# Graph layer with gathered neighbour rows: two column-copied tiles per block instead of one, group sums added in PSUM by TensorE, and one one-hot instruction per block

## The chip, the cores and the metric

The kernel runs on one core of one Trainium2 chip. The metric is device microseconds (us) of one execution, lower is better. In the profile PE is TensorE (PEld its weight loads), DVE is VectorE, ACT is ScalarE, POOL is GpSimd and SP the engine that only issues DMAs.

## The reference

A graph has 12,500 nodes of 128 features and 212,500 edges that are sorted by destination. Each edge makes a message from its source node's row and its own 128 features; the messages of a node are averaged, and the node is updated with a layer norm and a residual, and normalised once more.

```
msg_in = jnp.concatenate([x[src], edge_attr], axis=-1)
msg = jax.nn.relu(msg_in @ W_msg + b_msg)
summed = jax.ops.segment_sum(msg, dst, num_segments=n)
counts = jax.ops.segment_sum(jnp.ones((msg.shape[0],), x.dtype), dst, num_segments=n)
mean_msg = summed / jnp.maximum(counts, 1.0)[:, None]
h = jnp.concatenate([x, mean_msg], axis=-1) @ W_upd + b_upd
h = (h - mu) * jax.lax.rsqrt(var + LN_EPS) * gamma + beta
x = _layernorm(x + jax.nn.relu(h + x), axis=-1)
```

## The kernel before, in words

**Setup (about the first 60 us).** The product x @ W_msg[:128] + b_msg is made for all nodes and stored in DRAM as `y_rows`, one row of 128 values for each node. The transposed x stays in SBUF as the first half of the tensor `acc`; the second half of `acc` is free space, from which smaller buffers are carved (so the trace calls all of them `acc`).

**Blocks.** The edges are cut into NB = 104 blocks of 2048 edges: 16 tiles of 128 edges, in 4 groups of 4 tiles. Blocks go in order, `half` 0 and 1 by turns; blocks 6 to 101 run in a hardware loop (`Fori`) of 24 turns whose body holds 4 blocks (`QUADS`, `QUAD`). GpSimd has no loop: all its gathers are written out.

For every group of a block the engines do this, each in its own order and tied by semaphores:

- GpSimd gathers rows of `y_rows` by the source index, one indirect DMA (L520) for each tile of 128 edges, into a ring `rows` of 8 groups (`gather_block`, L524). It may run two blocks ahead: a ring slot is free when its earlier content was added (`added`).
- TensorE multiplies the edge features with the lower half of W_msg into the PSUM bank `zp` of the group (`edge_products`, L622).
- VectorE adds the gathered rows to it and writes `msg` (L1035), ScalarE applies ReLU (L447).
- VectorE makes a one-hot of the edges' places within a window of 48 nodes (`make_onehot`, L859, once for each group). TensorE multiplies it with the messages and with ones (`window_sums`, L630 and L634), and so has sums and counts of 48 nodes in a PSUM bank.
- VectorE adds these 96 columns to a ring of four segments in SBUF at a place that it reads into a register (`accumulate`, L872; the registers come four at a time from `bases_of`, once per block).

**The last tile of a block goes another way.** From block 6 on the 16th tile isn't gathered. Instead its 128 source columns of the resident transposed x are copied one by one into `turned_x`, and TensorE multiplies them with the upper half of W_msg (L624). Such a copy is 128 partitions x 4 bytes. It is issued with its source address in a register. In block b the lists of block b + 1 are worked on: after each group's ReLU, ScalarE loads 16 addresses into 16 registers with one instruction (`register_values`, L298) and makes 16 copies (L436); VectorE does the same after each add (L1000). Four groups with 16 + 16 copies make 128. The bias goes with the rows of `rows`, which hold `bias_msg` in that tile's place.

**Node update.** In block b the 120 nodes of tile b - 2 are finished (`update_tile`): `first` (group 1) rolls the overlap of one segment onto the next (L923); `second` (group 2) takes the products of TensorE (L653 to L655) and ends in the moments (L941 to L914); ScalarE takes a square root (L424); `third` (group 3) normalises, applies ReLU and makes the second moments (L920 to L914, with a memset L968 that clears the segment); ScalarE takes the second root; `fourth` (group 3) writes the result (L920, L980). SP stores it.

The order on VectorE within group s is: one-hot(s); `first` in group 1; wait for the product, for the gathered rows; add; load of 16 registers; 16 copies; accumulate the sum of the group before; `second` or `third` and `fourth`.

Of the kernel before, what the change touches and what calls it, by code (L numbers as in the profile page):

```python
# [45 lines left out]
COLUMN_TILE = TILES - 1  # L46
DVE_COLUMNS = 64
ACT_COLUMNS = P - DVE_COLUMNS
# [26 lines left out]
def graph_layer(nc, xT, x_rows, edgesT, src_tiles, dst_tiles, dst_rows, w_msg, b_msg, w_upd, b_upd, gamma, beta,  # L75
# [8 lines left out]
    SEG = NT + WINDOW  # L84
    assert (NB - 2 - LISTED) % QUAD == 0 and LISTED % 2 == 0
# [6 lines left out]
    columns_dram = nc.dram_tensor("columns_of_blocks", [NB, P], I32).ap()  # L92

    with ExitStack() as ctx:
# [11 lines left out]
        onehot = sb("onehot", [P, GROUPS, GROUP, WINDOW])  # L106
# [55 lines left out]

        ring = carve(2 * SEGMENTS * SEG).rearrange("p (a n) -> p a n", a=2)
        turned_x = carve(2 * P).rearrange("p (a n) -> p a n", a=2)
        turned_at = [2 * SEGMENTS * SEG + half * P for half in range(2)]
        column_f = carve(NB)
        column_i = carve(P).bitcast(I32)
        column_at = carve(2 * P).bitcast(I32).rearrange("p (a n) -> p a n", a=2)
        places = carve(1 + GROUPS * NB).bitcast(I32)
        y_out = acc[:, 1, COLS - STAGED:COLS].rearrange("p (k n) -> p k n", k=YRING)  # L170
# [21 lines left out]
        hp = banks[:, 6:8, :]  # L192

# [18 lines left out]
        acc_zeroed = sem("acc_zeroed")  # L212
# [20 lines left out]
        acc_done = sem("acc_done")  # L233
# [32 lines left out]
        STEPS = 13  # L266
# [20 lines left out]
        def segment(t):  # L287

            return slice(t % SEGMENTS * SEG, t % SEGMENTS * SEG + SEG)

        def products_of(half):
            return [(hp[0:NT, half, 0:F], hp[0:NT, half, F:2 * F], hp[0:NT, half, 2 * F:2 * F + 1])]

        def products_of_last():
            return [(hp[0:NT, 0, t * F:(t + 1) * F], hp[0:NT, 1, t * F:(t + 1) * F],
                     hp[0:NT, 0, REST * F + t:REST * F + t + 1]) for t in range(REST)]
# [18 lines left out]
        def _(sp):  # L315
# [27 lines left out]
            def fetch(i, half, stores=True, lists=True):  # L343

                b = block_of(i, half)

                sp.wait_ge(z_ready, GROUPS * (b - 2) + GROUPS)
                sp.dma_start(edge_buf[:, half, :], edgesT[bass.ds(b, 1), :, :].rearrange("a p n -> p (a n)"))\
                  .then_inc(edges_in[half], 16)
                if stores:  # L350

                    sp.wait_ge(upd_step, STEPS * (b - 3))
                    node_store(sp, b - 4, half, out_stored[half])
                node_load(sp, b - 2, half, node_in[half])
                if lists:

                    sp.wait_ge(dve_columns, GROUPS * (b - LISTED) + 1)
                    sp.wait_ge(act_columns, GROUPS * (b - LISTED) + 1)
                    column_list(b + 1, 1 - half)
# [6 lines left out]
            fetch(2, 1, lists=False)  # L366
            sp.wait_ge(columns_out, 16)
            column_list(LISTED, 0)
            with sp.Fori(0, QUADS) as k:
                for q in range(QUAD):  # L370
                    fetch(LISTED // 2 + 2 * k + q // 2, q % 2)
            fetch(NB // 2 - 1, 0, lists=False)
# [34 lines left out]
        def _(act):  # L407
# [5 lines left out]
            def zero(columns):  # L413
                act.activation(columns, zeros[:, :].to_broadcast([P, columns.shape[1]]), ACT.Copy).then_inc(acc_zeroed, 1)

# [11 lines left out]
            def columns(i, half, s):  # L427

                slot = 1 - half
                each = ACT_COLUMNS // GROUPS  # L430
                at = DVE_COLUMNS + s * each
                values = register_values(mybir.EngineType.Activation, column_at[0:1, slot, at:at + each],
                                         COLUMN_BASE, COLUMN_BASE + 4 * (n_nodes - 1))
                for e, value in enumerate(values):
                    to = turned_at[slot] + at + e + COLS
# [4 lines left out]
            def relu(i, half, updates=True, ahead=False):  # L440
                b = block_of(i, half)
                if ahead:
# [11 lines left out]
            zero(ring[:, :, :].rearrange("p a n -> p (a n)"))  # L454
# [27 lines left out]
            relu(1, 0)  # L482
            relu(1, 1)
            relu(2, 0)
            act.nop().then_inc(act_columns, 1)
            relu(2, 1, ahead=True)
            with act.Fori(0, QUADS) as k:
                for q in range(QUAD):
                    relu(LISTED // 2 + 2 * k + q // 2, q % 2, ahead=True)
            relu(NB // 2 - 1, 0)  # L490
            relu(NB // 2 - 1, 1)
# [18 lines left out]
        def _(pool):  # L510
# [77 lines left out]
        def _(pe):  # L588
# [24 lines left out]
            def edge_products(s, edges, early=None, turned=None):  # L613


                for j in range(GROUP):
                    tile = GROUP * s + j
                    x_cols = early_turned[early][:, j * P:(j + 1) * P] if early is not None else None
                    if turned is not None and tile == COLUMN_TILE:
                        x_cols = turned  # L620
# [17 lines left out]
            def sum_group(group, s, first=False):  # L638

                bank = s % 2  # L640
                pe.wait_ge(relu_done, group + 1)
                pe.wait_ge(onehot_ready, group + 1)
                if not first:

                    pe.wait_ge(acc_done, group - 1)
                window_sums(sums[:, bank, 0:WINDOW], sums[:, bank, WINDOW:2 * WINDOW], s, onehot[:, s, :, :])\
                    .then_inc(sums_ready, 1)
# [10 lines left out]
            def update_tile(n, half, seg, landed_at):  # L658
                pe.wait_ge(node_in[half], landed_at)
                update(n, products_of(half), lambda _: xT_buf[:, half, :],  # L660
                       lambda _: ring[:, 0, seg.start:seg.start + NT], lambda _: ring[:, 1, seg.start:seg.start + NT])
# [21 lines left out]

            for group in range(GROUPS, EARLY):
                turn(group)
                if group in (5, 7):
                    sum_group((group - 5) // 2, (group - 5) // 2, first=True)
            sum_group(2, 2)

            def run_block(i, half, early=False, updates=True, turned=False, seg=None):  # L690
                b = block_of(i, half)
                for s in range(GROUPS):
# [7 lines left out]
                    if turned and s == GROUPS - 1:  # L700

                        pe.wait_ge(dve_columns, GROUPS * (b - LISTED + 1) + 1)
                        pe.wait_ge(act_columns, GROUPS * (b - LISTED + 1) + 1)
                    edge_products(s, edge_buf[:, half, :], early=group if early else None,
                                  turned=turned_x[:, half, :] if turned else None).then_inc(z_ready, 1)
                    sum_group(group - 1, (s - 1) % GROUPS)
                    if s == 2 and updates:
                        if early:
                            pe.wait_ge(consts_in, 16 * 4)
                        update_tile(b - LAG, half, seg, 32 * i)  # L710

            run_block(0, 1, early=True, updates=False)
            run_block(1, 0, early=True, seg=segment(0))
            run_block(1, 1, seg=segment(1))
            pe.wait_ge(column_f_made, 1)
            pe.matmul(hp[0:NB, 0, 0:P], column_f, ident[:, :], start=True, stop=True,
                      skip_group_check=True).then_inc(columns_turned, 1)
            run_block(2, 0, seg=segment(2))
            run_block(2, 1, seg=segment(3))
            with pe.Fori(0, QUADS) as k:  # L720
                for q in range(QUAD):
                    run_block(LISTED // 2 + 2 * k + q // 2, q % 2, turned=True, seg=segment(LISTED + q - LAG))
            run_block(NB // 2 - 1, 0, turned=True, seg=segment(NB - 2 - LAG))
            run_block(NB // 2 - 1, 1, seg=segment(NB - 1 - LAG))
            sum_group(NS - 1, GROUPS - 1)
            t0 = NB - LAG
            update(UPDATES - 1, products_of_last(), lambda t: x_all[:, (t0 + t) * NT:(t0 + t + 1) * NT],
                   lambda t: ring[:, 0, segment(t0 + t).start:segment(t0 + t).start + NT],
                   lambda t: ring[:, 1, segment(t0 + t).start:segment(t0 + t).start + NT])

            broken = pe.value_load(violation[0:1, 0:1], min_val=0, max_val=1)
            with pe.If(broken != 0):
# [16 lines left out]
                with pe.Fori(0, NTILES) as t:  # L749
                    pe.wait_ge(g_node_in, 32 * (t + 1))  # L750
                    update(t + UPDATES, products_of(0), lambda _: xT_buf[:, 0, :],
# [6 lines left out]
        def _(dve):  # L758
# [46 lines left out]
            prepared(dve.tensor_scalar(first_at[:, :], first_seg[:, :], float(SEG), None, ALU.mult))  # L805

            prepared(dve.tensor_scalar(past[0:NB, :], late[0:NB, :], float(-NT), None, ALU.is_le))
# [5 lines left out]
            prepared(dve.scalar_tensor_tensor(far[0:NB, :], past[0:NB, :], float(WINDOW), late[0:NB, :],  # L813
                                              ALU.mult, ALU.subtract))
            prepared(dve.scalar_tensor_tensor(far[0:NB, :], over[0:NB, :], float(-SEGMENTS * SEG), far[0:NB, :],
                                              ALU.mult, ALU.add))
            prepared(dve.tensor_scalar(far[0:NB, :], far[0:NB, :], first_at[0:NB, 0:1], 0.0, ALU.add, ALU.max))
            prepared(dve.tensor_scalar(found_at[0:NB, :], far[0:NB, :], float(SEGMENTS * SEG - WINDOW), None, ALU.min))
# [29 lines left out]
            dve.wait_ge(places_in, 16)  # L848
# [5 lines left out]
            def make_onehot(i, half, s, first=False):  # L854
# [340 lines left out]
```

## Time and profile before

| what | value |
|---|---|
| median of three runs | 2006.28 us (2003.12 to 2012.57) |
| the profiled execution, its own time | 2006.81 us |
| its span in the trace | 2005.0 us |
| busy: PE, PEld | 80%, 77% |
| busy: POOL, DVE, ACT | 75%, 70%, 47% |
| mean granted TensorE clock | 0.612 of full |

Busy shares are averages over the span. "issue" in a view is idle time in which the engine waited for nothing that the profile shows; register loads, waits and branches belong there, as they are not counted as busy. A timeline row gives the start of an instruction (or of a run of equal ones), how long it or the run took, and in brackets how long the engine was idle before it.

### The profile page before, as it was taken

The numbers are of one execution on the slowest core, as the hardware profiler recorded it, in microseconds if no ns is written. First come the engines' busy times: TensorE is split into PE (matmuls) and PEld (weight loads), VectorE is DVE, ScalarE is ACT, GpSimd is POOL, SyncE is SP. The second block draws the span as 40 slices with busy tenths as digits, with TensorE's granted clock in tenths as the row PEclk, the third lists the DMA queues.
The fourth block names the chain that finished last, engine by engine and source line by source line (L and its number), as shares of the span: only waits on it lengthen the run. The fifth ranks groups of instructions, "written<-read, shape, count | busy, mean of one in ns | idle before, by whom it ended". The sixth has DMA issues, their size and how long they took to land.

```text
span 2005.0 us, 45381 instructions
## 1 busy us (share of the span) xinstructions
PE 1594.3 (80%) x9490; PEld 1549.3 (77%) x9490; DVE 1396.6 (70%) x9280; ACT 946.0 (47%) x6845; POOL 1501.9 (75%) x1575
## 2 busy tenths in 40 slices
PE   6989767777879777878878779878777887788776
PEld 5879767777878777878878779777777877788776
DVE  4467777767767667767767767667667667767674
ACT  1235555445455454454445444545545544545541
POOL 7777777777777777777777777777777777777773
PEclk8965677766555666555556655556666556556565
DMA  9744344434434334344344344343343343343341
GB/s 295 237 140 124 107 127 126 124 106 127 125 106 127 120 109 126 108 123 126 105 126 124 105 128 122 106 127 123 106 128 122 107 127 109 122 127 115 114 123 42
DMA packets 127598, 250.11 MB, mean 125 GB/s; under 512 B 46056, under 2 KB 85282, under 8 KB 113890
## 3 DMA queue, kind: packets, MB, share of 16 engines
q1 hardware_dynamic: 75337, 141.59, 21.3%
q0 software_dynamic: 50048, 102.60, 19.0%
q10 hardware_dynamic: 1921, 3.43, 0.6%
q14 instruction: 280, 2.29, 0.4%
q8 instruction: 12, 0.20, 0.0%
HBM read 234.43 MB, written 13.06 MB: 123 GB/s over the span
## 4 chain that ended last, share of the span: by engine, by line
POOL 72%; issue 23%; PE 2%; DVE 1%; DMA 1%; ACT 0%; POOLq 0%; SPq 0%; DVEq 0%
POOL rows L520 72%; PE banks L598 1%; DMA acc<-xT 1%; DVE acc L772 0%; DMA y_rows<-acc 0%; PE banks L624 0%; PE banks L622 0%; DMA rows<-y_rows,src_idx 0%; PE banks L609 0%; DVE most L788 0%; DVE least L786 0%; PE banks L653 0%; PE banks L630 0%; ACT rows L419 0%; DVE stats L909 0%
## 5 line engine op out<-in xcount | busy, mean ns | idle before, releaser
L520 POOL DMA_INDIRECT rows<-y_rows,src_idx x1468 | 1406.6, 958 | 447.7 <-issue 447.7
L630 PEld LDWEIGHTS banks<-onehot,msg 128*128 128x128 f32 x3328 | 667.4, 297 | 416.4 <-issue 273.7
L630 PE MATMUL banks<-onehot,msg 128*128 128x48 f32 x3328 | 684.0, 372 | 374.4 <-ACT msg L447 367.6
L622 PE MATMUL banks<-wm,edge_buf 128*128 128x128 f32 x3328 | 756.0, 397 | 0.0
L436 ACT ACTIVATE acc<-acc 128x4 uint8 x6208 | 633.4, 190 | 218.6 <-issue 215.6
L622 PEld LDWEIGHTS banks<-wm,edge_buf 128*128 128x128 f32 x3328 | 659.9, 293 | 0.0
L1000 DVE COPY acc<-acc 128x4 uint8 x6208 | 505.3, 197 | 183.6 <-issue 183.4
L447 ACT ACTIVATE msg<-msg 128x512 f32<-128x512 f32 x416 | 258.9, 622 | 278.0 <-DVE msg L1035 243.4
L1035 DVE TENSOR_TENSOR msg<-banks,rows 128x512 f32<-128x512 f32 x404 | 277.3, 686 | 149.8 <-DMA rows<-y_rows,src_idx 126.6
L424 ACT ACTIVATE stdev<-moments,eps 120x1 f32<-120x1 f32 (+1 forms) x206 | 60.7, 294 | 511.3 <-DVE moments L914 508.1
L859 DVE TENSOR_TENSOR onehot<-iota_f,dst_rel 128x192 f32<-128x192 f32 x416 | 146.4, 352 | 109.9 <-issue 106.1
L634 PEld LDWEIGHTS banks<-onehot,ones 128*128 128x128 bf16 x1664 | 161.1, 150 | 0.0
L634 PE MATMUL banks<-onehot,ones 128*128 128x48 bf16 x1664 | 138.3, 211 | 0.0
L872 DVE TENSOR_TENSOR acc<-acc,banks 128x96 f32 x416 | 103.5, 249 | 19.2 <-PE banks L634 16.2
L653 PE MATMUL banks<-wu,xT_buf 128*120 128x128 f32 x204 | 77.4, 483 | 0.0
L654 PE MATMUL banks<-wu,acc 128*120 128x128 f32 x210 | 66.3, 420 | 0.0
L909 DVE BATCH_NORM_STATS2 stats<-hid 120x6 f32<-120x128 f32 x204 | 60.0, 294 | 7.1
L520 POOL DMA_INDIRECT rows<-y_rows,first_idx x48 | 47.6, 992 | 14.9 <-issue 14.9
L920 DVE RECIPROCAL rstd<-stdev 120x1 f32<-120x1 f32 (+1 forms) x206 | 32.6, 158 | 37.3 <-ACT stdev L424 36.9
L624 PE MATMUL banks<-wm,acc 128*128 128x128 f32 x194 | 56.6, 391 | 0.0
L654 PEld LDWEIGHTS banks<-wu,acc 128*120 128x120 f32 x210 | 56.1, 322 | 0.0
L655 PEld LDWEIGHTS banks<-ident,acc 128*120 128x120 f32 x210 | 56.1, 322 | 0.0
(90 smaller groups left out, 721.4 us busy)
## 6 DMA issues: line engine op xcount, KB each, us to landing
edge_buf<-edgesT SPq DMA_DIRECT2D x104, 1024.0 KB
rows<-y_rows,src_idx POOLq DMA_INDIRECT x1468
acc<-xT SPq DMA_DIRECT2D x25, 256.0 KB, 6.5
y_rows<-acc SPq DMA_DIRECT2D x25, 256.0 KB, 5.2
xT_buf<-xT SPq DMA_DIRECT2D x102, 60.0 KB
x_buf<-x_rows SPq DMA_DIRECT2D x102, 60.0 KB
out<-out_buf SPq DMA_DIRECT2D x102, 60.0 KB
acc<-columns_of_blocks SPq DMA_DIRECT2D x97, 0.5 KB
```

The source lines that it names most:

```text
L436: ins = act.activation(x_bytes[:, 4 * to:4 * to + 4], x_bytes[:, bass.ds(value - COLUMN_BASE, 4)], ACT.Copy)
L447: act.activation(msg[:, s, :], msg[:, s, :], ACT.Relu).then_inc(relu_done, 1)
L520: pool.indirect_dma_start(into[:, j * F:(j + 1) * F], None, table, bass.IndirectOffsetOnAxis(ap=indices[:, tile:tile + 1].bitcast(U32), ax ...
L622: last = pe.matmul(z, edges[:, tile * P:(tile + 1) * P], wm[:, 1, :], start=True, stop=x_cols is None)
L630: pe.matmul(bank_sum, msg[:, s, j * F:(j + 1) * F], hot[:, j, :], start=(first and j == 0), stop=(final and j == GROUP - 1), skip_group_ch ...
L634: last = pe.matmul(bank_count, ones[:, :], hot[:, j, :].bitcast(BF16)[:, 1::2], start=(first and j == 0), stop=(final and j == GROUP - 1), ...
L653: pe.matmul(own, x_t(t), wu[:, 0, :], start=True, stop=True, skip_group_check=True)
L654: pe.matmul(summed, total(t), wu[:, 1, :], start=True, stop=True, skip_group_check=True)
L859: dve.tensor_tensor(onehot[:, s, :, :], iota_f[:, 0:WINDOW].unsqueeze(1).to_broadcast([P, GROUP, WINDOW]), dst_rel[:, b, s, :].unsqueeze(2 ...
L872: dve.tensor_tensor(ring[:, :, bass.ds(base, WINDOW)], ring[:, :, bass.ds(base, WINDOW)], sums[:, s % 2, 0:2 * WINDOW].rearrange("p (a w) ...
L1000: ins = dve.tensor_copy(x_bytes[:, 4 * to:4 * to + 4], x_bytes[:, bass.ds(value - COLUMN_BASE, 4)])
L1035: dve.tensor_tensor(msg[:, s, :], zp[:, s, :], rows[:, slot, :], ALU.add).then_inc(added[slot], 1)
```

## The change

It changes four things.

1. The last two tiles of a block go by column copies: 256 copies per block instead of 128, and 14 gathers per block on GpSimd instead of 15. The copies are split 112 on VectorE and 144 on ScalarE, for each group in two chunks of 14 and two of 18. A chunk's registers are loaded right after the copies of the chunk before; the first chunk of a block is loaded ahead of the first add or ReLU.
2. TensorE adds a group's sums and counts to one of four PSUM banks at a column that it takes from a register (`start=False`). VectorE's `accumulate` is gone; TensorE loads the four places of a block's groups itself. A bank is cleared by VectorE (`zero_segments`), and counts are made for 32 partitions instead of 128. In group 1 ScalarE copies the finished bank to SBUF (`copy_segment`) after its copies, and VectorE waits for that (`seg_copied`) before `first` in group 2, ahead of the add of group 2. The node update's products use that same bank.
3. One one-hot instruction of 16 x 48 columns per block, double buffered, instead of four of 4 x 48.
4. `fourth` of a node tile moves from group 3 to group 0 of the next block.

```diff
+COLUMN_TILES = 2
+DVE_CHUNKS = (14, 14)
+ACT_CHUNKS = (18, 18)
...
 def relu(i, half, ...):
     if ahead:
-        act.wait_ge(columns_in[1 - half], 16 * (i + half - LISTED // 2 + 1))
+        values = load_columns(slot, at, ACT_CHUNKS[0])
     for s in range(GROUPS):
+        if s == GROUPS - 1 and listed:
+            act.wait_ge(columns_in[half], 16 * (i + 2 - LISTED // 2))
         act.wait_ge(added[GROUPS * half + s], i + 1)
         act.activation(msg[:, s, :], msg[:, s, :], ACT.Relu).then_inc(relu_done, 1)
+        if ahead:
+            for k, many in enumerate(ACT_CHUNKS):
+                copy_columns(slot, at, values)
+                at += many
+                if k + 1 < len(ACT_CHUNKS) or s + 1 < GROUPS:
+                    values = load_columns(slot, at, ACT_CHUNKS[(k + 1) % len(ACT_CHUNKS)])
+        if s == 1 and updates:
+            copy_segment(i, half, bank, before)
         if s >= 2 and updates:
             square_root(b - LAG, s - 2)
-        if ahead:
-            columns(i, half, s)
...
+def copy_segment(i, half, bank, before):
+    act.wait_ge(sums_ready, GROUPS * b)
+    act.activation(seg_sums[:, half, :, :].rearrange("p a n -> p (a n)"), banks[:, bank, 0:2 * SEG], ACT.Copy)\
+       .then_inc(seg_copied, 1)
...
-                        tiles = min(tiles, GROUP - 1)
+                        tiles = min(tiles, GROUP - COLUMN_TILES)
...
 def sum_group(...):
-    window_sums(sums[:, bank, 0:WINDOW], sums[:, bank, WINDOW:2 * WINDOW], s, onehot[:, s, :, :])\
+    for j in range(GROUP):
+        pe.matmul(seg_places[:, bass.ds(place, WINDOW)], msg[:, s, j * F:(j + 1) * F],
+                  onehot[:, half, GROUP * s + j, :], start=False, stop=(j == GROUP - 1), skip_group_check=True)
+    for j in range(GROUP):
+        last = pe.matmul(seg_places[0:COUNTED, bass.ds(place + SEG, WINDOW)], ones[:, 0:COUNTED],
+                         onehot[:, half, GROUP * s + j, :].bitcast(BF16)[:, 1::2],
+                         start=False, stop=(j == GROUP - 1), skip_group_check=True)
...
 def run_block(i, half, ...):   # vector
+    make_onehot(i, half)
+    if ahead:
+        values = load_columns(slot_next, at, DVE_CHUNKS[0])
     for s in range(GROUPS):
-        make_onehot(i, half, s)
-        if s == 1 and updates:
-            dve.wait_ge(acc_done, GROUPS * b)
+        if s == 2 and updates:
             first()
+        dve.wait_ge(sums_ready, GROUPS * (b - 1) + s + 1)
         dve.wait_ge(z_ready, group + 1)
         dve.tensor_tensor(msg[:, s, :], zp[:, s, :], rows[:, slot, :], ALU.add).then_inc(added[slot], 1)
         if ahead:
-            columns(i, half, s)
-        accumulate(group - 1, (s - 1) % GROUPS, bases[s])
+            for k, many in enumerate(DVE_CHUNKS):
+                copy_columns(slot_next, at, values)
+                at += many
+                if k + 1 < len(DVE_CHUNKS) or s + 1 < GROUPS:
+                    values = load_columns(slot_next, at, DVE_CHUNKS[(k + 1) % len(DVE_CHUNKS)])
+        if s == 0 and updates and before:
+            fourth(out_stored[1 - half], 16 * (i + half - 2))
```

The first place where the order moves is ScalarE, from group 0 to group 2 of one block in the loop. TENSOR_LOAD is the instruction that fills the registers, ISA and REGISTER_ALU rows compute what a wait compares with, `acc` is `turned_x`. Before:

```order
L443 ISA
L447 ACTIVATE msg<-msg 128x512
L299 TENSOR_LOAD acc
L436 ACTIVATE acc<-acc 128x4 x16
L447 ACTIVATE msg<-msg 128x512
L299 TENSOR_LOAD acc
L436 ACTIVATE acc<-acc 128x4 x16
L447 ACTIVATE msg<-msg 128x512
L423 ISA
L424 ACTIVATE stdev<-moments,eps 120x1
```

And now, from the first copies of group 0 on:

```order
L436 ACTIVATE acc<-acc 128x4 x18
L304 TENSOR_LOAD acc
L436 ACTIVATE acc<-acc 128x4 x18
L304 TENSOR_LOAD acc
L460 ACTIVATE msg<-msg 128x512
L436 ACTIVATE acc<-acc 128x4 x18
L304 TENSOR_LOAD acc
L436 ACTIVATE acc<-acc 128x4 x18
L304 TENSOR_LOAD acc
L443 ISA
L445 ISA
L446 ACTIVATE acc<-banks 128x336
```

Each group now has two register loads and 36 copies, every load stands behind copies and not behind a ReLU, and the copy of the PSUM bank (L446) stands behind all of them.

The second place is VectorE, the start of a block in the loop, up to the add of group 0 and, before, its copies. Before:

```order
L299 TENSOR_LOAD acc
L858 ISA
L859 ISA
L859 TENSOR_TENSOR onehot<-iota_f,dst_rel 128x192
L1018 REGISTER_ALU
L1028 ISA
L1031 REGISTER_ALU
L1035 TENSOR_TENSOR msg<-banks,rows 128x512
L299 TENSOR_LOAD acc
L1000 COPY acc<-acc 128x4 x16
```

And now:

```order
L898 TENSOR_TENSOR acc<-iota_f,dst_rel 128x768
L304 TENSOR_LOAD acc
L1040 REGISTER_ALU
L1041 ISA
L1051 ISA
L1055 TENSOR_TENSOR msg<-banks,rows 128x512
```

The one-hot is four times as wide and stands once in a block, and the load ahead of the add is one of 14 source addresses instead of four places.

The third place is VectorE again, group 1 up to the `first` of the node update (L923 before, L1008 now; the add is L1035 before). Before:

```order
L859 TENSOR_TENSOR onehot<-iota_f,dst_rel 128x192
L923 TENSOR_TENSOR acc<-acc 128x2x48
L1018 REGISTER_ALU
L1035 TENSOR_TENSOR msg<-banks,rows 128x512
L299 TENSOR_LOAD acc
L1000 COPY acc<-acc 128x4 x16
```

And now, up to the add of group 2:

```order
L1055 TENSOR_TENSOR msg<-banks,rows 128x512
L1004 COPY acc<-acc 128x4 x14
L304 TENSOR_LOAD acc
L1004 COPY acc<-acc 128x4 x14
L304 TENSOR_LOAD acc
L1008 TENSOR_TENSOR acc<-acc 128x2x48
L1040 REGISTER_ALU
L1041 REGISTER_ALU
L1055 TENSOR_TENSOR msg<-banks,rows 128x512
```

`first` has moved from ahead of the add of group 1 to ahead of that of group 2; eight loads per block replace five, and each but the block's first stands behind copies.

## Rows read from the trace of the kernel before

**Rows 1.** The page, part 1: busy time, share and instructions of each engine.
```profile
PE 1594.3 (80%) x9490; PEld 1549.3 (77%) x9490; DVE 1396.6 (70%) x9280; ACT 946.0 (47%) x6845; POOL 1501.9 (75%) x1575
```
**Rows 2.** The page, part 4: the chain that ended last, by engine.
```profile
POOL 72%; issue 23%; PE 2%; DVE 1%; DMA 1%; ACT 0%; POOLq 0%; SPq 0%; DVEq 0%
```
**Rows 3.** The groups by line: busy, mean ns of one, idle before, releaser.
```profile
L520 POOL DMA_INDIRECT rows<-y_rows,src_idx x1468 | 1406.6, 958 | 447.7 <-issue 447.7
L436 ACT ACTIVATE acc<-acc 128x4 uint8 x6208 | 633.4, 190 | 218.6 <-issue 215.6
L1000 DVE COPY acc<-acc 128x4 uint8 x6208 | 505.3, 197 | 183.6 <-issue 183.4
L859 DVE TENSOR_TENSOR onehot<-iota_f,dst_rel 128x192 f32<-128x192 f32 x416 | 146.4, 352 | 109.9 <-issue 106.1
...
L419 ACT ACTIVATE rows<-banks 128x512 f32<-128x512 f32 x5 | 3.0, 598 | 39.7 <-PE banks L609 39.7
...
L414 ACT ACTIVATE acc<-zeros 128x1344 f32<-128x1344 f32 x1 | 1.3, 1322 | 0.0
```
**Rows 4.** The timeline of ScalarE: start us, us, engine, line, operation, count, idle before.
```profile
1005.59 0.29 ACT L424 ACTIVATE stdev<-moments,eps 120x1 f32<-120x1 f32 x1 [1.87 <-DVE moments L914]
1006.67 1.64 ACT L436 ACTIVATE acc<-acc 128x4 uint8 x16 [0.78 <-issue]
1008.21 0.61 ACT L447 ACTIVATE msg<-msg 128x512 f32<-128x512 f32 x1
1008.95 1.63 ACT L436 ACTIVATE acc<-acc 128x4 uint8 x16
1010.82 0.63 ACT L447 ACTIVATE msg<-msg 128x512 f32<-128x512 f32 x1 [0.24 <-DVE msg L1035]
1011.88 1.63 ACT L436 ACTIVATE acc<-acc 128x4 uint8 x16 [0.44 <-issue]
```
**Rows 5.** The timeline of VectorE: third, fourth, one-hot, adds and copies, `first`, `second`.
```profile
1003.48 0.15 DVE L920 RECIPROCAL rstd<-stdev 120x1 f32<-120x1 f32 x1
...
1005.38 0.18 DVE L914 BATCH_NORM_AGGREGATE moments<-stats 120x2 f32<-120x6 f32 x1
...
1006.12 0.35 DVE L980 TENSOR_SCALAR out_buf<-hid,moments,rstd 120x128 f32<-120x128 f32 x1
1006.88 0.36 DVE L859 TENSOR_TENSOR onehot<-iota_f,dst_rel 128x192 f32<-128x192 f32 x1 [0.42 <-issue]
...
1009.94 0.25 DVE L923 TENSOR_TENSOR acc<-acc 128x96 f32<-128x96 f32 x1
1010.11 0.68 DVE L1035 TENSOR_TENSOR msg<-banks,rows 128x512 f32<-128x512 f32 x1
1011.18 1.25 DVE L1000 COPY acc<-acc 128x4 uint8 x16 [0.39 <-issue]
...
1018.15 0.28 DVE L941 TENSOR_TENSOR xbeta<-x_buf,beta_b 120x128 f32<-120x128 f32 x1
...
1019.71 0.18 DVE L914 BATCH_NORM_AGGREGATE moments<-stats 120x2 f32<-120x6 f32 x1
```
**Rows 6.** The timeline of VectorE where its loop turns (once in four blocks).
```profile
1043.67 0.35 DVE L980 TENSOR_SCALAR out_buf<-hid,moments,rstd 120x128 f32<-120x128 f32 x1
1047.72 0.41 DVE L859 TENSOR_TENSOR onehot<-iota_f,dst_rel 128x192 f32<-128x192 f32 x1 [3.71 <-issue]
```
**Rows 7.** The waits, longest first: engine, line, waited for, total us, times, longest us.
```profile
ACT stdev L424 <- DVE moments L914: 508.1, 204, 8.2
...
ACT msg L447 <- DVE msg L1035: 243.4, 191, 4.4
...
DVE msg L1035 <- DMA rows<-y_rows,src_idx: 126.6, 71, 3.9
```
**Rows 8.** Busy us in 100 us of the loop: PE, PEld, DVE, ACT, POOL; clock, DMA share, GB/s.
```profile
1000.00:1100.00 100.00, 80.04 (x470) 77.77 (x469) 71.52 (x492) 49.56 (x368) 75.91 (x80) 0.60 0.41 125
```

More of the change, by code:

```diff
@@ L285, in block_of, with products_of, seg_bank @@
             return 2 * i + half
[L287 to L296, printed above, removed]
+        def products_of(bank):
+            return [(banks[0:NT, bank, 0:F], banks[0:NT, bank, F:2 * F], banks[0:NT, bank, 2 * F:2 * F + 1])]
+        def seg_bank(t):
+            return 4 + t % SEGMENTS
         def register_values(eng, ap, least, most):
@@ L715, in _ @@
             pe.wait_ge(column_f_made, 1)
[L716 to L719, printed above, removed]
+            for c in range(COLUMN_TILES):
+                last = pe.matmul(banks[0:NB, c, 0:P], column_f[:, c, :], ident[:, :], start=True, stop=True,
+                                 skip_group_check=True)
@@ L725, in _ @@
[L725 to L729, printed above, removed]
+                    run_block(LISTED // 2 + 2 * k + q // 2, q % 2, turned=True, bank=seg_bank(LISTED + q - LAG))
+            run_block(NB // 2 - 1, 0, turned=True, bank=seg_bank(NB - 2 - LAG))
@@ L731, in _ @@
+            run_block(NB // 2 - 1, 1, bank=seg_bank(NB - 1 - LAG))
+            sum_group(NS - 1, GROUPS - 1, 1, load_places(NS - 1, 1)[0])
+            update(UPDATES - 1, [products_of(t)[0] for t in range(REST)],
+                   lambda t: x_all[:, (NB - LAG + t) * NT:(NB - LAG + t + 1) * NT],
+                   lambda t: seg_last[:, t, 0, 0:NT], lambda t: seg_last[:, t, 1, 0:NT])
             broken = pe.value_load(violation[0:1, 0:1], min_val=0, max_val=1)
@@ L1001, in columns, with add_overflow, run_block @@
                 ins.then_inc(dve_columns, 1)
[L1003 to L1004 removed]
+            def add_overflow(onto, seg):
+                return dve.tensor_tensor(onto[:, :, 0:WINDOW], onto[:, :, 0:WINDOW], seg[:, :, NT:SEG], ALU.add)
+            def run_block(i, half, early=False, updates=True, before=True, stores=True, listed=False, ahead=False,
+                          final=False, bank=None):
@@ L1005, in run_block, with roll @@
                 b = block_of(i, half)
+                slot_next = 1 - half
                 if updates:
-                    first, second, third, fourth = update_tile(b - LAG, half, [segment(seg), segment(seg + 1)],
-                                                               stats_ready[2 * half:2 * half + 2], i)
-                bases = bases_of(GROUPS * b - 1, GROUPS)
+                    def roll():
+                        dve.wait_ge(seg_copied, b - LAG + 1)
+                        if not before:
+                            return dve.nop()
+                        return add_overflow(seg_sums[:, half, :, :], seg_sums[:, 1 - half, :, :])
+                    first, second, third, _ = update_tile(b - LAG, half, bank, roll, stats_ready[2 * half:2 * half + 2], i,
+                                                          zeroed=bank - 4)
@@ L1010, in run_block @@
+                if updates and before:
+                    _, _, _, fourth = update_tile(b - LAG - 1, 1 - half, bank, None,
+                                                  stats_ready[2 * (1 - half):2 * (1 - half) + 2], i + half - 1,
+                                                  done_before=STEPS - 2)
+                at = 0
+                make_onehot(i, half)
+                if ahead:
+                    values = load_columns(slot_next, at, DVE_CHUNKS[0])
                 for s in range(GROUPS):
@@ L1141, in _ @@
                     t = m - 1
-                    first, second, third, fourth = update_tile(t + UPDATES, 0, [], g_stats, m, t * NT)
+                    first, second, third, fourth = update_tile(
+                        t + UPDATES, 0, 6, lambda: dve.tensor_copy(sums_now[:, :, :], acc[:, :, bass.ds(t * NT, NT)]),
+                        g_stats, m)
                     first()
```

305 lines of the change are left out of this document (149 added, 156 removed).

## The prediction

> **What bounds the kernel now.** I read the chain of waits first, then the groups by line, the timelines of ScalarE and VectorE, and the waits. Busy shares point at TensorE (80%) [rows 1], but the chain that ended last is GpSimd with 72% and "issue" with 23% [rows 2]: GpSimd's own pace. Each gather is 958 ns busy and (1406.6 + 447.7) / 1468 = 1.263 us from one to the next [rows 3]; nothing else makes it wait. 15 gathers make a block of 18.95 us, and 97 of the 104 blocks (5 to 101) make column copies. The other engines wait inside a block: ScalarE 508 us for VectorE's moments and 243 us for its adds, VectorE 127 us for gathered rows [rows 7]. So every block has slack on ScalarE and VectorE, and the question is how much.
>
> **What it removes.** One gather per block: 97 x 1.263 = 123 us, if GpSimd still sets the pace. Its new block is 14 x 1.263 = 17.7 us. On VectorE four accumulates, three of four one-hot instructions and one load of four registers go.
>
> **What it adds: copies.** 16 copies took 1.63 us on ScalarE [rows 4] and 1.25 us on VectorE [rows 5]. Less the length of the last one (190 and 170 ns, near the means of [rows 3]) and over 15 steps that is 96 ns and 72 ns each. 144 on ScalarE are 13.8 us, 112 on VectorE 8.1 us per block.
>
> **What it adds: register loads.** This is the largest term. A load isn't counted as busy; it shows as "issue" ahead of the copies. From the start of the square root to the copies behind it are 6.67 - 5.59 = 1.08 us, from ReLU to copies 1.06 us [rows 4], though one lasts 0.29 and the other 0.63 us: the gap follows the start of the instruction ahead, so it is the load's own time, about 1.05 us for 16 registers. On VectorE it is 1.07 us from add to copies, and a load of four, which the one-hot doesn't even use, keeps it 1006.88 - 1006.12 = 0.76 us behind the instruction ahead [rows 5]. So a load holds up whatever stands behind it. For 18 registers I take 1.15 us on ScalarE and for 14 on VectorE 1.0 us (scaling between the four and the sixteen).
>
> How much of a load lies beside copies that still run? The one row that shows it: the ReLU at 1008.21 stood behind 16 copies, and its copies came 0.74 us after its start, not 1.06 [rows 4]. So 0.33 us were hidden. I take that for ScalarE, and 0.15 us for VectorE, whose instructions are shorter and show no such case. Net, from the end of a chunk's last step to the next instruction: 0.77 us on ScalarE and 0.86 us on VectorE. The bounds are nothing (hidden entirely) and 1.15 and 1.0 (not at all). A chunk with its load is 18 x 0.096 + 0.77 = 2.50 us on ScalarE and 14 x 0.072 + 0.86 = 1.87 us on VectorE. Eight of each per block: 20.0 and 15.0 us, more than the 17.7 us that GpSimd needs, before any of the other work.
>
> **What it adds: a chain from ScalarE back to VectorE.** In group 1 ScalarE copies the PSUM bank after all its copies, and VectorE's `first`, ahead of the add of group 2, waits for that. So both engines' streams lie end to end. From the end of the add of group 0:
>
> - ScalarE: ReLU 0.61, two chunks with loads 5.0, ReLU 0.61, two chunks with loads 5.0, the bank copy. That copy has 336 columns; between 512 columns in 598 ns and 1344 in 1322 ns [rows 3] it is 0.44 us. Sum 11.7 us.
> - VectorE: `first` 0.25, register arithmetic of the waits 0.2, add 0.69, two chunks 3.7, `second` 1.74 (1018.15 to 1019.89) [rows 5]: 6.6. Group 3: 0.2, add 0.69, chunks 1.9 and 1.0, `third` 2.08 (1003.48 to 1005.56) [rows 5]: 5.9. The next block: one-hot of 768 columns (0.352 us for 192 [rows 3]; the add of 512 took 0.68 [rows 5], so 1.03 ns a column) 0.95, a load 1.0, 0.2, add 0.69: 2.8.
> - The loop turn, once in four blocks: VectorE was idle 3.71 us there [rows 6] against 0.42 us at another block's start [rows 5]. Now that was hidden behind GpSimd; then it is on the path: 3.0 / 4 = 0.75.
>
> The block: 11.7 + 6.6 + 5.9 + 2.8 + 0.75 = 27.7 us. Checked against plain throughput: VectorE alone is 15.0 + four adds 2.7 + one-hot 0.95 + the update's 4.6 + waits 0.8 + turn 0.75 = 24.8 us, ScalarE 20.0 + 2.5 + 0.6 + 0.4 = 23.5 us. Either alone is past 18.95, and the chain adds three more.
>
> **What costs nothing.** TensorE: a second pair of column tiles (+0.5 us per block), four places to load (at most 1 us), smaller weights for the counts. It is busy 80 us in 100 [rows 8], 15.2 us per block, and would wait in a block of 27.7; its cover is gone only below some 17 us. Its clock (0.60 in that stretch, between its two levels) may fall to 1.2 GHz throughout or not; TensorE isn't on the path. The moved `fourth` (0.55 us on VectorE in group 0) lies beside ScalarE's longer half. PSUM clearing instead of SBUF clearing: 336 columns either way, inside `third`. Setup and the last two blocks, which have no copies and find their rows gathered ahead: 0, with bounds of -10 and +10 us.
>
> **Sum.** 97 x (27.7 - 18.95) = +849 us. Against the profiled execution's own 2006.8 us (0.03% over the median of three) that is **2856 us**. The price of a load moves it most: eight net loads lie on the path, so 0.1 us each is 78 us in all.
>
> By the Trainium skill ("Advanced Engine Details and Errata", sections on the sequencer loop and on engine queue depths), an engine instruction is pushed into a queue of 8 on ScalarE and VectorE and others are executed meanwhile. If a load could start as soon as the last copy is in that queue, it would overlap with eight copies, by the steps above 0.77 us on ScalarE and 0.58 on VectorE; an estimate by that page is then a block of about 24.5 us and 2545 us in all.
>
> **Rivals.**
>
> 1. *The loads run well ahead of the copies.* They stand behind 18 short instructions, a place where this kernel never had one; before, they stood behind a ReLU or a root that had to wait itself. Against it: in the one queued case only 0.33 us were hidden. Half of each net price gone is 4 x 0.39 + 4 x 0.43 = 3.3 us per block: 24.4 us, 2535 us; all of it 21.2 us, 2225 us. The Trainium skill's rule above is this case. Chance 0.17 (of it 0.04 beyond half).
> 2. *The streams cost more than their sum*: sequencer work between load and add, more frequent instruction fetch in a ScalarE body of more than twice the instructions. VectorE's body is long already and its rows show no such stop between two turns. At one more stop of 3.0 us on either engine per turn, plus 0.1 us a load: 29.3 us, 3010 us. Chance 0.08. The Trainium skill ("Advanced Engine Details and Errata", ISA cache) gives the instruction store two lines of 256 instructions, so that a longer body can't stay in it.
> 3. *GpSimd still sets the pace: faster.* All loads vanish behind copies, and ScalarE and VectorE don't wait for each other. ScalarE's busy time alone would be 13.8 + 2.5 + 0.6 + 0.4 = 17.3 us against 17.7, so it decides at a block below 18.95 us, that is when all loads, the turn and 6 us of the hand-over are free. Then 2006.8 - 123 = 1884 us. For it speaks that VectorE is rid of accumulates and one-hots (about 2 us); against it every row on loads. Chance 0.03.
> 4. *The second tile isn't effective*, or the copies split otherwise: the built order shows eight chunks of 18 and of 14 in each block, so this has 0.01, with a time near the present one.
>
> **Numbers.** Forecast 0.71; it covers 2650 to 2980. The range takes in half of rival 1: 2560 to 2980. A measurement of this kernel can tell some 0.5% from no change: faster 0.03, same 0.01, slower 0.96.
>
> **What would show it.** Right: in the loop a block of 27 to 28 us; ScalarE with 18-copy runs, 0.7 to 0.8 us of "issue" idle between two of them; VectorE waiting some 3 us per block for ScalarE's bank copy before `first`; GpSimd waiting for VectorE's adds by 9 or 10 us per block; TensorE waiting longer for ReLU. The chain would go through DVE and ACT with much "issue". Wrong: idle between runs under 0.4 us (rival 1), stops of 3 us in mid-body (rival 2), or a chain that is still GpSimd (rival 3).

## The result and the profile after

The changed kernel takes 3453.42 us (median of 4 runs, 3446.07 to 3459.54), the kernel before 2004.7 us in the same runs: 1.722 times as long, 95% interval 1.715 to 1.728. Slower was forecast, at 2856 us with a range of 2560 to 2980; the added time is 1447 us where 849 were forecast.

The page of the changed kernel, its parts 1 and 4:

```profile
PE 1811.2 (53%) x9686; PEld 1664.3 (48%) x9687; DVE 1733.8 (50%) x13212; ACT 1739.4 (51%) x14707; POOL 1389.2 (40%) x1478
...
issue 38%; DVE 30%; ACT 24%; PE 3%; DVEq 3%; ACTq 1%; DMA 0%; SPq 0%
```

GpSimd, 72% of the chain before [rows 2], is gone from it. VectorE, ScalarE and idle time that no wait explains ("issue") make 92%. No engine is busy for much more than half of the time, so it is not work that fills the added time. The groups (busy, mean ns of one, idle before them) say where the idle time lies:

```profile
L541 POOL DMA_INDIRECT rows<-y_rows,src_idx x1371 | 1293.2, 943 | 1973.0 <-DVE msg L1055 1670.5
L436 ACT ACTIVATE acc<-acc 128x4 uint8 x13968 | 1408.2, 189 | 1091.2 <-issue 1091.2
L1004 DVE COPY acc<-acc 128x4 uint8 x10864 | 952.9, 185 | 862.3 <-issue 862.2
```

1091 us on ScalarE and 862 us on VectorE lie ahead of column copies, against 219 and 184 us before [rows 3]; GpSimd, with 97 gathers fewer, waits 1670 us for VectorE's adds. The wait of VectorE for the bank copy is its largest after those ahead of its own copies (wait view: total us, times, longest us):

```profile
DVE acc L1008 <- ACT acc L446: 410.0, 101, 4.5
```

The timeline of ScalarE shows one group's pattern (start us, us, idle before):

```profile
1502.99 0.63 ACT L460 ACTIVATE msg<-msg 128x512 f32<-128x512 f32 x1
1503.52 1.81 ACT L436 ACTIVATE acc<-acc 128x4 uint8 x18
1508.13 1.82 ACT L436 ACTIVATE acc<-acc 128x4 uint8 x18 [2.80 <-issue]
...
1515.46 1.81 ACT L436 ACTIVATE acc<-acc 128x4 uint8 x18
1520.10 1.82 ACT L436 ACTIVATE acc<-acc 128x4 uint8 x18 [2.82 <-issue]
1522.42 0.63 ACT L460 ACTIVATE msg<-msg 128x512 f32<-128x512 f32 x1 [0.51 <-issue]
```

The two loads of a group do not cost the same. Behind the second chunk the engine idles 0.5 us; between the two chunks it idles 2.8 us, every time. The forecast had one price, 0.77 us. The loads can be read by their source line, in a window that holds one of them (count, then minimum/median/maximum ns, start); first the one behind a second chunk, then the one behind a first chunk, on ScalarE and then in the same order on VectorE:

```profile
L304 ACTq TENSOR_LOAD <-acc x1: 1468/1468/1468, 1501.1 to 1501.1; - x1
...
L304 ACTq TENSOR_LOAD <-acc x1: 3868/3868/3868, 1504.2 to 1504.2; - x1
...
L304 DVEq TENSOR_LOAD <-acc x1: 1317/1317/1317, 1512.5 to 1512.5; - x1
...
L304 DVEq TENSOR_LOAD <-acc x1: 3174/3174/3174, 1503.1 to 1503.1; - x1
```

The two of ScalarE both fill 18 registers, the two of VectorE both fill 14. And the slow ones start early: that of ScalarE at 1504.2, when the run of 18 copies that began at 1503.52 with a step of 0.096 us had made 8, so 10 were still to start. VectorE has the same pattern of fast and slow gaps; the last row is its stop where the loop turns:

```profile
1502.81 1.31 DVE L1004 COPY acc<-acc 128x4 uint8 x14
1506.29 1.09 DVE L1004 COPY acc<-acc 128x4 uint8 x14 [2.17 <-issue]
...
1509.06 0.18 DVE L935 BATCH_NORM_AGGREGATE moments<-stats 120x2 f32<-120x6 f32 x1
1512.51 0.96 DVE L898 TENSOR_TENSOR acc<-iota_f,dst_rel 128x768 f32<-128x768 f32 x1 [3.27 <-issue]
```

**Theories.** What tells the slow load from the fast one? Words of the list are 4 bytes. The first chunks start at words 0, 28, 56, 84 (VectorE) and 112, 148, 184, 220 (ScalarE), the second ones at 14, 42, ... and 130, 166, ... All first starts are multiples of four, no second one is. *Theory A*: a load fetches aligned groups of four words at once and one word at a time otherwise. *Theory B*: the slow load stands between two chunks of copies and waits for queued copies whose registers it replaces; the fast one is followed by a ReLU. *Theory C*: it is the mere number of loads.

### The profile page after: what moved, and what is told of

It is laid out like the page before. It is cut to its first block, busy times and chain, and to the rows that moved or that the text cites. A ratio compares the mean times of both kernels' runs of the same rounds, so it can differ in the third digit from the quotient of the medians.

```text
span 3444.3 us, 57644 instructions
## 1 busy us (share of the span) xinstructions
PE 1811.2 (53%) x9686; PEld 1664.3 (48%) x9687; DVE 1733.8 (50%) x13212; ACT 1739.4 (51%) x14707; POOL 1389.2 (40%) x1478
## 4 chain that ended last, share of the span: by engine, by line
issue 38%; DVE 30%; ACT 24%; PE 3%; DVEq 3%; ACTq 1%; DMA 0%; SPq 0%
ACT acc L436 19%; DVE acc L1004 13%; DVE msg L1055 6%; ACT msg L460 4%; DVE acc L898 3%; DVEq L304 2%; DVE stats L930 1%; ACT acc L446 1%; DVE hid L970 1%; ACTq L304 1%; DVE hid L957 1%; DVE banks L905 1%; DVE hid L965 1%; PE banks L643 1%; PE banks L619 1%
## 5 line engine op out<-in xcount | busy, mean ns | idle before, releaser
L541 POOL DMA_INDIRECT rows<-y_rows,src_idx x1371 | 1293.2, 943 | 1973.0 <-DVE msg L1055 1670.5
L436 ACT ACTIVATE acc<-acc 128x4 uint8 x13968 | 1408.2, 189 | 1091.2 <-issue 1091.2
L1004 DVE COPY acc<-acc 128x4 uint8 x10864 | 952.9, 185 | 862.3 <-issue 862.2
L668 PE MATMUL banks<-acc,msg 128*128 128x48 f32 x3328 | 711.0, 381 | 1079.0 <-ACT msg L460 1078.4
L668 PEld LDWEIGHTS banks<-acc,msg 128*128 128x128 f32 x3328 | 670.2, 299 | 1157.2 <-issue 1157.2
L1008 DVE TENSOR_TENSOR acc<-acc 128x96 f32<-128x96 f32 x104 | 27.1, 261 | 410.1 <-ACT acc L446 410.0
L672 PE MATMUL banks<-acc,ones 128*32 128x48 bf16 x1664 | 137.2, 211 | 0.0
L898 DVE TENSOR_TENSOR acc<-iota_f,dst_rel 128x768 f32<-128x768 f32 x104 | 99.8, 959 | 71.9 <-issue 69.5
L645 PE MATMUL banks<-wm,acc 128*128 128x128 f32 x388 | 117.9, 406 | 0.0
L645 PEld LDWEIGHTS banks<-wm,acc 128*128 128x128 f32 x388 | 102.6, 323 | 0.0
L672 PEld LDWEIGHTS banks<-acc,ones 128*32 128x32 bf16 x1664 | 83.4, 109 | 34.0
L446 ACT ACTIVATE acc<-banks 128x336 f32<-128x336 f32 x102 | 46.0, 451 | 52.7 <-issue 52.7
L941 DVE RECIPROCAL rstd<-stdev 120x1 f32<-120x1 f32 (+1 forms) x206 | 32.8, 159 | 78.1 <-issue 77.0
```

The costliest lines, as they stand in the source:

```text
L436: ins = act.activation(x_bytes[:, 4 * to:4 * to + 4], x_bytes[:, bass.ds(value - COLUMN_BASE, 4)], ACT.Copy)
L541: pool.indirect_dma_start(into[:, j * F:(j + 1) * F], None, table, bass.IndirectOffsetOnAxis(ap=indices[:, tile:tile + 1].bitcast(U32), ax ...
L645: last = pe.matmul(z, x_cols, wm[:, 0, :], start=False, stop=True)
L668: pe.matmul(seg_places[:, bass.ds(place, WINDOW)], msg[:, s, j * F:(j + 1) * F], onehot[:, half, GROUP * s + j, :], start=False, stop=(j = ...
L672: last = pe.matmul(seg_places[0:COUNTED, bass.ds(place + SEG, WINDOW)], ones[:, 0:COUNTED], onehot[:, half, GROUP * s + j, :].bitcast(BF16 ...
L898: dve.tensor_tensor(onehot[:, half, :, :], iota_f[:, 0:WINDOW].unsqueeze(1).to_broadcast([P, TILES, WINDOW]), dst_rel[:, b, :, :].rearrang ...
```

## The experiments

Where no number of runs is given, a version was run once. The kernel before took 2009.14 us beside the first, second, third and fifth of these experiments (one run), 2006.48 us beside the fourth, sixth and seventh (nine runs, on another chip) and 2004.42 us beside the last two (thirteen runs, on a third chip).

**Loads in fours.** The order of the instructions stays; only the chunks' sizes change.

```diff
-DVE_CHUNKS = (14, 14)
-ACT_CHUNKS = (18, 18)
+DVE_CHUNKS = (12, 16)
+ACT_CHUNKS = (16, 20)
```

> The changed kernel with chunks of 12 and 16 registers on VectorE and 16 and 20 on ScalarE, instead of 14, 14 and 18, 18: the same 112 and 144 copies and the same number of loads, but every load begins at a multiple of four words of the list and takes a multiple of four. Theory A (a load fetches aligned groups of four words at once, one word at a time otherwise): the 2.8 us of idle time between two chunks of ScalarE and the 2.2 us of VectorE fall under 0.6 us, the block from 33.8 to about 22.9 us, the run to about 2380 us (2250 to 2550). Theory B (a load that stands between two chunks of copies must wait for the queued copies, whose registers it replaces): the idle times stay at 2 to 3 us, about 3450 us. Theory C (plain count: two loads per group instead of one): no change, 3450 us.

Measured: 2356.56 us, beside 2009.14 us for the kernel before. ScalarE's timeline and all its loads (half of them fill 16 registers, half 20, so the maximum is one of 20):

```profile
1505.19 1.62 ACT L436 ACTIVATE acc<-acc 128x4 uint8 x16
1507.01 2.02 ACT L436 ACTIVATE acc<-acc 128x4 uint8 x20 [0.20 <-issue]
...
L304 ACTq TENSOR_LOAD <-acc x776: 1007/1238/1287, 128.8 to 2300.4; - x194
```

The idle time between chunks is 0.20 us instead of 2.8. A load of 20 takes about 1.25 us, less than one of 18, and one of 16 takes 1.01. Theories B and C fall for the changed kernel: the same place in the queue, the same count, and 1097 us less. This edit changes both where a load starts and how many words it takes; the next one changes the start alone.

**The list shifted by two words in the kernel before.**

```diff
-        column_at = carve(2 * P).bitcast(I32).rearrange("p (a n) -> p a n", a=2)
+        column_at = carve(2 * (P + 4)).bitcast(I32).rearrange("p (a n) -> p a n", a=2)[:, :, 2:2 + P]
```

> The kernel before with its list of source columns stored two words further on, so that each load of 16 registers begins at word 2 of a group of four; nothing else differs. Theory A: a load of 16 takes about 3.5 us instead of 1.05, ScalarE and VectorE become the bound, block of about 26 us, 2700 us (2450 to 2900). Theories B and C: 2005 us, as no load stands between two chunks of copies and the count is the same.

Measured: 2782.83 us against 2009.14. ScalarE's loads of 16 in the kernel before and in this one, and this one's timeline of ScalarE:

```profile
L299 ACTq TENSOR_LOAD <-acc x388: 1004/1020/1224, 133.3 to 1952.7; - x194
...
L299 ACTq TENSOR_LOAD <-acc x388: 3422/3457/3649, 133.7 to 2728.0; - x194
```

```profile
1503.51 1.63 ACT L436 ACTIVATE acc<-acc 128x4 uint8 x16 [1.95 <-issue]
1505.05 0.61 ACT L447 ACTIVATE msg<-msg 128x512 f32<-128x512 f32 x1
1507.60 1.63 ACT L436 ACTIVATE acc<-acc 128x4 uint8 x16 [1.94 <-issue]
```

The loads take 3.46 us instead of 1.02 in an otherwise unchanged kernel, where none stands between copies. That is theory A, shown from the other side: the start alone decides between fast and slow, and all 16 words of a load that starts two words off are slow, though 12 of them lie in whole groups of four.

**Loads in fours and an early bank copy.**

```diff
         act.activation(msg[:, s, :], msg[:, s, :], ACT.Relu).then_inc(relu_done, 1)
+        if s == 1 and updates:
+            copy_segment(i, half, bank, before)
         if ahead:
...
-        if s == 1 and updates:
-            copy_segment(i, half, bank, before)
```

> The run with loads in fours, and ScalarE copies the finished PSUM bank right behind the ReLU of group 1 instead of behind that group's 36 column copies. Chain theory (the bank copy laid ScalarE's and VectorE's streams end to end): VectorE's wait for it (410 us in the changed kernel) falls to near nothing, the block to about 20.0 us, 2100 us (2000 to 2250). Rival (plain load of the two engines sets the block): within 2% of the run with loads in fours.

Measured: 2106.72 us, 250 us under the run with loads in fours alone. VectorE's wait for the bank copy in that run, then in this one, and the chain of this one:

```profile
DVE acc L1008 <- ACT acc L446: 278.6, 101, 3.0
...
DVE acc L1008 <- ACT acc L446: 4.1, 4, 1.0
```

```profile
DVE 63%; issue 16%; PE 14%; DVEq 5%; DMA 1%; ACT 1%; SPq 0%
```

The end-to-end chain of the prediction was there. With both faults mended the kernel is still 5% slower than the one before, and the chain goes mostly through VectorE.

**The early bank copy alone**, in the changed kernel with its chunks of 14 and 18.

> The changed kernel with its chunks of 14 and 18, and only the PSUM bank copy moved ahead of the column copies of group 1. With the slow loads still in place both engines are loaded alone to about 31 us per block: 3200 us (3100 to 3350), so this edit alone gives back some 200 us. If the end-to-end chain were the larger cause, it would be under 2900 us.

Measured: 3179.75 us, so this edit alone gives 274 us, and loads in fours on top of it 1073 us. In either order the loads are some 1085 us and the bank copy some 260 us of the 1447. The other 100 us are what two column tiles cost even so; the loop turns are a part of that, as the run with eight blocks per turn shows.

**One column tile**, the rest of the change kept.

```diff
-COLUMN_TILES = 2
-DVE_CHUNKS = (14, 14)
-ACT_CHUNKS = (18, 18)
+COLUMN_TILES = 1
+DVE_CHUNKS = (16,)
+ACT_CHUNKS = (16,)
```

> The changed kernel with one column tile per block as before (15 gathers, 64 and 64 copies in chunks of 16), so PSUM accumulation, the wide one-hot and the moved last step alone. If those cost nothing, GpSimd's 15 gathers set the pace again and the run is 2005 us within 1%, with more slack on VectorE than before. If the bank copy or the places that TensorE loads bind by themselves, it is over 2050 us.

Measured: 2011.75 us against 2009.14, and the chain that ended last is GpSimd's again:

```profile
POOL 72%; issue 23%; PE 2%; DVE 1%; DMA 1%; ACT 0%; POOLq 0%; SPq 0%; DVEq 0%
```

PSUM sums, the wide one-hot and the moved last step together cost nothing and gain nothing that these two runs can tell (0.1%) while GpSimd sets the pace. The late bank copy is here as well (VectorE waits 145 us for it), beside GpSimd's gathers.

**Eight blocks per loop turn**, on the run with loads in fours and the early copy.

```diff
-QUAD = 4
+QUAD = 8
...
-LISTED // 2 + 2 * k + q // 2
+LISTED // 2 + QUAD // 2 * k + q // 2
```

> The run with loads in fours and the early bank copy, with eight blocks in the loop body instead of four (12 turns instead of 24). If a turn stops VectorE for about 3 us on the path, half of them gone gives 12 x 3 = 36 us: 2070 us (2055 to 2085), and VectorE's idle time ahead of the one-hot falls from 70 to 35 us. If the turn is hidden, or a longer body stops it in the middle instead, 2107 us within 0.5%.

Measured: 2069.95 us, 37 us less for 12 turns less: 3.1 us each, or 2.8 us if each run is set against its own kernel before. VectorE's idle time ahead of the one-hot without and with this edit:

```profile
DVE acc L898 <- issue: 70.2, 23, 3.4
...
DVE acc L898 <- issue: 38.4, 22, 3.2
```

The 23 stops were all at turns. Of the 22, eleven are at turns and last about 3 us as before; the other eleven lie inside the longer bodies, one in each, and last 0.44 us. So a longer body did add a stop on VectorE, but a short one.

**Two column tiles and one by turns**, the chunks in fours, the bank copy early; 14.5 gathers per block.

```diff
+COLUMN_TILES_OF = (2, 1)
-DVE_CHUNKS = (12, 16)
-ACT_CHUNKS = (16, 20)
+DVE_CHUNKS = ((12, 16), (16,))
+ACT_CHUNKS = ((16, 20), (16,))
```

> Loads in fours and the early bank copy, but two column tiles only in blocks of half 0 and one in those of half 1: 192 copies per block on average and 14.5 gathers. By the steps so far a heavy stretch costs VectorE about 20 us and a light one 15, less on average than GpSimd's 14.5 x 1.263 = 18.3 us, and GpSimd may run two blocks ahead. So GpSimd sets the pace again and 49 of its gathers are gone: 62 us under the kernel before, 1945 us (1935 to 1965). If the two halves don't average, because a ring of two blocks is too short, it is 1980 us or more.

Measured: 1994.71 us (5 runs), ratio 0.9945 (0.9931 to 0.9959). That is 0.5% under the kernel before, but 50 us over the expectation. The gathers, and VectorE's one-hot beside the long one:

```profile
L545 POOL DMA_INDIRECT rows<-y_rows,src_idx x1419 | 1403.2, 989 | 432.8 <-issue 432.8
...
1027.40 0.95 POOL L545 DMA_INDIRECT rows<-y_rows,src_idx  x1 [0.30 <-issue]
1028.65 1.66 POOL L545 DMA_INDIRECT rows<-y_rows,src_idx  x1 [0.31 <-issue]
```

```profile
1028.54 0.96 DVE L902 TENSOR_TENSOR acc<-iota_f,dst_rel 128x768 f32<-128x768 f32 x1
```

GpSimd is idle only for the usual 0.3 us ahead of each gather, but its gathers take 989 ns on average instead of 958; 1419 x 31 ns is 44 us of the missing 50. The time would fit the expectation's other branch (a ring of two blocks is too short, 1980 us or more), but the trace speaks against it. Where GpSimd does wait for a ring slot, the profile shows idle time released by VectorE's add, 1670 us of it in the changed kernel; here there is none. And the add that frees a group's slot ended at least 12 us before the group's first gather started, every time.

What the long gathers share is the wide one-hot on VectorE. All 77 gathers of more than 1.15 us started while one ran; of the 1281 gathers that touch no one-hot none is that long, and their mean is 955 ns. The other 138 take 50 us more than at that mean. A gather that starts under the one-hot takes what is left of the one-hot plus some 0.82 us, if that is more than its usual 0.95: here 1029.50 - 1028.65 + 0.82 = 1.67 us. So the wide one-hot holds up GpSimd's gathers. In the kernel before, whose one-hots last 0.35 us, only 23 gathers were over 1.15 us and none over 1.36. Narrower one-hots in this version were not tried, so what they would give back is not shown. Little slack is left beside GpSimd, too: the chain that ended last no longer names it.

```profile
DVE 49%; PE 32%; issue 13%; DVEq 3%; ACT 2%; DMA 1%; SPq 0%
```

**The same with eight blocks per turn, and the kernel before with eight as a control.**

> The run with two and one column tiles by turns, with eight blocks in the loop body. In that run 48 us of GpSimd's gathers are waits for ring slots that VectorE frees late (gathers of 1.3 us at two places in a pair of blocks, against 0.95). Theory (VectorE's loop turns, 3 us each, eat the slack of the two-block ring): half the turns gone gives back 12 to 36 us, 1960 to 1983 us. Rival (the heavy block alone outruns the ring): within 0.3% of 1995 us.

> The kernel before with eight blocks in its loop body, as a control: its turns are hidden behind GpSimd's gathers, so the time stays at 2006 us within 0.3%. If turns cost something there too, it is up to 36 us less.

Measured: 1978.12 us (4 runs), ratio 0.9871 (0.9854 to 0.9887), and for the control 1999.73 us (10 runs), ratio 0.9977 (0.9967 to 0.9987). The first is the fastest version found, 1.3% under the kernel before. Its chain is GpSimd's:

```profile
POOL 71%; issue 22%; PE 3%; DVE 2%; DMA 1%; ACT 0%; DVEq 0%; SPq 0%; POOLq 0%
```

The time lies in the expected range, but the theory that gave the range doesn't hold: there was no wait for slots to give back. In this run too the add that frees a slot ended at least 8 us before the first gather into it, and all 76 gathers of more than 1.15 us started under a wide one-hot. The gathers take 978 ns on average, 11 less than before. Those that touch a one-hot cost 42 us extra instead of 50, and the others take 947 ns instead of 955, on another chip. Why the loop's length changes how often the two meet is open. The control gains 5 us though GpSimd, which has no loop, sets the pace there: its gathers take 954 ns instead of 958, about 6 us in all, and 10 of them instead of 23 are over 1.15 us.

## Why the prediction was right and wrong

- *GpSimd sets the pace before, and 123 us are all that the change can take away.* The pace is right: one column tile with the rest of the change is at 2011.75 us. That each gather less gives 1.263 us wasn't reached: with one less in half of the blocks the gain was 12 us instead of 62, and 26 us with eight blocks per turn.
- *Copies: 96 and 72 ns each.* Right on ScalarE, where 18 take 1.81 us. On VectorE 14 take 1.09 us in the second chunk, as forecast, but 1.30 us in the first.
- *The price of a load, "for 18 registers 1.15 us, for 14 1.0 us", scaled between the four and the sixteen of the rows.* This step failed, and it decided the miss. Measured are 1.47 us for an aligned start and 3.87 us for the other on ScalarE, 1.32 and 3.17 us on VectorE, and half of all loads are of the second kind. The bounds given for a load, 1.15 and 1.0 us, were far too low as well. The kernel before had in its loop only loads that start at and count multiples of four; the scaling went past what they showed, and the diff's 14 and 18 were the place to doubt it.
- *Hidden behind copies: 0.33 us on ScalarE, 0.15 on VectorE.* Wrong too, in the other direction: a load starts with some ten copies outstanding, which hides about 1 us on ScalarE. That is rival 1, given 0.17, and with loads in fours it is what is left: 0.20 us of idle time and a run of 2357 us, between the 2535 and 2225 us that this rival was priced at. In the changed kernel it was outweighed. So two errors pulled against each other: had all loads been fast, the kernel would have come out 500 us under the forecast and not 600 over it. By the Trainium skill ("Advanced Engine Details and Errata", engine queue depths) eight instructions may be queued on ScalarE. Here ten copies had yet to start, two more than that; the trace agrees with the figure only roughly.
- *The chain.* Right in its order, short in its terms with loads. The hand-overs of one block, from the timelines of ScalarE and VectorE of the changed kernel:

```profile
1514.93 0.63 ACT L460 ACTIVATE msg<-msg 128x512 f32<-128x512 f32 x1 [4.79 <-DVE msg L1055]
...
1529.93 0.45 ACT L446 ACTIVATE acc<-banks 128x336 f32<-128x336 f32 x1 [0.56 <-issue]
...
1548.33 0.63 ACT L460 ACTIVATE msg<-msg 128x512 f32<-128x512 f32 x1 [1.43 <-DVE msg L1055]
```

```profile
1530.42 0.26 DVE L1008 TENSOR_TENSOR acc<-acc 128x96 f32<-128x96 f32 x1 [4.35 <-ACT acc L446]
...
1538.57 0.18 DVE L935 BATCH_NORM_AGGREGATE moments<-stats 120x2 f32<-120x6 f32 x1
...
1546.00 0.96 DVE L898 TENSOR_TENSOR acc<-iota_f,dst_rel 128x768 f32<-128x768 f32 x1
```

From ReLU to ReLU it is 33.4 us: ScalarE up to the end of the bank copy 15.4 us (forecast 11.7), VectorE's group 2 8.3 (6.6), group 3 7.2 (5.9), the next block's start 2.3 (2.8). The four blocks of a loop body take 33.5, 32.8, 33.1 and 35.8 us, the turn included, a mean of 33.8 us against 27.7; 97 times the 6.1 us is 592 us, and 597 us were missing. The idle time between two chunks accounts for it: 2.8 us instead of 0.77 on ScalarE and 2.2 instead of 0.86 on VectorE. The two gaps of each on this chain make 6.7 us, and the other loads cost a little less than forecast.
- *The loop turn, 3.0 us on the path.* Right: 3.1 us each. The Trainium skill ("Runtime: NRT & Kernel Launch", instruction fetch mechanics) says that a taken branch out of the two pages at hand has to fetch its target first. The 3.27 us stop of VectorE at the turn agrees; that it is such a fetch no run here shows.
- *Rival 2 (more stops in a longer body).* No: the idle time ahead of the one-hot is in 23 stops, one for each turn back. Twice the body added a stop of 0.44 us inside it, far from the 3 us of this rival. *Rival 3 (faster).* No: its condition, loads that vanish, wasn't met. With both faults mended it is still 2107 us. The version that is 1.3% faster makes 192 copies per block instead of 256 and is another kernel.

The Trainium skill ("Runtime: NRT & Kernel Launch", instruction fetch mechanics) says that loads cost about 200 ns for each register. The unaligned ones here do (3.87 / 18 = 0.215 us, 3.46 / 16 = 0.216 us); loads in aligned fours take 1.02 us for 16, which is 0.064 us each. By that page's price the loads of the kernel before would take 3.2 us, and the measurement decides.

What stays open: the one-hot's hold on the gathers was read from the traces and not tested by a run with narrow one-hots, nor is it shown what in that instruction does it. Only starts two words off a multiple of four were measured, not one or three. And why 18 registers take more than 20 was not measured apart; a fetch of four groups of four and two single words fits (1.02 + 2 x 0.22 = 1.46 us).

## What to carry to other kernels

A load of many registers is a cost of its own: give each an aligned start and a multiple of four words, and put it behind a queue full of short instructions, where about 1 us of it is hidden. When a price in the trace comes from one size only, look at what is special about that size before scaling it. Put a hand-over between engines ahead of long work that it doesn't need, not behind it. And an expected time that comes true doesn't show its theory: look in the trace whether the wait that it names is there.

## What the runs showed of the hardware that was not expected

- Loads from SBUF into registers: 16 words in 1.02 us on ScalarE if they start at a multiple of four words, in 3.46 us if they start two words later; 20 in about 1.25 us, 18 in 1.47 us.
- A load starts while some ten queued copies have yet to start, and holds up only what stands behind it.
- Moving one 0.45 us bank copy ahead of 36 column copies is worth 250 us over 97 blocks.
- A gather on GpSimd that starts while VectorE's 0.96 us one-hot runs takes up to 1.7 us instead of 0.95: what is left of the one-hot plus 0.82 us. The gather's row shows no wait for it.
